# Two fused graph layers: fewer warm-up transposes, W2's sums moved, and a new order of operations in the fill

**Trace summary.** The page is one execution under the profiler, slowest core; times in us unless marked ns, Lnnn a source line. Parts: engine busy times, 40 slices in busy tenths (PEclk is TensorE's granted clock), DMA queues, the critical chain, the costliest instruction groups (busy, mean ns, idle before and its releaser), DMA issues.

```text
span 492.0 us, 10978 instructions
## 1 busy us (share of the span) xinstructions
PE 480.2 (98%) x3264; PEld 442.7 (90%) x3264; DVE 425.1 (86%) x1326; ACT 382.6 (78%) x992; POOL 324.1 (66%) x506
## 2 busy tenths in 40 slices
PE   7899999999999999999999999999999999999986
PEld 6778999999999999999999999999999999999975
DVE  4887888988888988888898888898888899888875
ACT  3858888778887877887877888877788787788762
POOL 5695666667666667766666766666776667776533
PEclk9999999999999999999999999999999999999999
DMA  8534433445543454543334543335454344540001
GB/s 264 165 33 76 95 92 59 71 75 96 95 91 73 54 88 79 96 92 90 60 67 75 96 94 91 71 53 81 89 96 92 84 59 77 77 76 21 23 23 43
DMA packets 48725, 39.75 MB, mean 81 GB/s; under 512 B 10816, under 2 KB 48064, under 8 KB 48704
## 3 DMA queue, kind: packets, MB, share of 16 engines
q1 hardware_dynamic: 48704, 39.50, 42.2%
HBM read 27.27 MB, written 8.39 MB: 72 GB/s over the span
## 4 chain that ended last, share of the span: by engine, by line
PE 91%; DVE 2%; POOL 2%; ACT 2%; issue 1%; DVEq 0%; POOLq 0%; ACTq 0%
PE bank L1058 79%; PE bank L1157 5%; PE bank L1123 3%; PE bank L1117 3%; PE bank L1081 1%; POOL W_lo L347 1%; POOL W2c L342 1%; ACT h L551 0%; ACT W2g L490 0%; DVE g L706 0%; ACT g L535 0%; DVE h_lo L691 0%; DVE gT_lo L691 0%; POOL y L405 0%; ACT h_hi L557 0%
## 5 line engine op out<-in xcount | busy, mean ns | idle before, releaser
L377 POOL TENSOR_TENSOR h_lo<-h,h_hi 128x512 fp32r<-128x512 f32 x29 | 37.5, 1294 | 71.0 <-ACT h_hi L557 71.0
L1058 PE MATMUL bank<-W_hi,gT_hi 128*128 128x256 f32 x256 | 72.5, 283 | 1.1 <-DVE gT_lo L691 1.0
L1058 PE MATMUL bank<-W_lo,gT_hi 128*128 128x256 f32 x256 | 72.4, 283 | 0.0
L1058 PE MATMUL bank<-W_hi,gT_lo 128*128 128x256 f32 x256 | 72.4, 283 | 0.0
L535 ACT ACTIVATE g<-g 128x512 f32<-128x512 f32 x64 | 40.5, 632 | 23.5 <-DVE g L706 23.5
L519 ACT ACTIVATE gT_hi<-bank 128x512 fp32r<-128x512 f32 x64 | 38.5, 601 | 24.7 <-PE bank L1157 24.7
L1058 PE MATMUL bank<-Wab_hi,hT_hi 128*128 128x512 f32 x128 | 53.1, 415 | 1.2 <-DVE hT_lo L726 1.2
L706 DVE SCALAR_TENSOR_TENSOR g<-bank,Dn,b_bc 128x512 f32<-128x512 f32 x64 | 48.1, 751 | 6.5 <-PE bank L1058 3.3
L691 DVE TENSOR_TENSOR uT_lo<-bank,uT_hi 128x512 fp32r<-128x512 f32 x32 | 22.1, 692 | 35.2 <-ACT uT_hi L523 35.2
L1058 PEld LDWEIGHTS bank<-W_hi,gT_hi 128*128 128x128 f32 x256 | 49.0, 191 | 3.2 <-issue 1.9
L1058 PE MATMUL bank<-Wab_lo,hT_hi 128*128 128x512 f32 x128 | 50.5, 395 | 0.0
(11 more groups left out here) (133 smaller groups left out, 1759.1 us busy)
## 6 DMA issues: line engine op xcount, KB each, us to landing
x_s<-x SPq DMA_DIRECT2D x32, 256.0 KB, 2.9
xT_s<-xT SPq DMA_DIRECT2D x32, 256.0 KB, 3.0
adjT_s<-adjT SPq DMA_DIRECT2D x32, 256.0 KB, 2.7
out<-y SPq DMA_DIRECT2D x31, 256.0 KB, 2.2
mean_bc<-mean_row SPq DMA_DIRECT2D x29, 128.0 KB, 6.3
WabT_raw<-WabT SPq DMA_DIRECT2D x2, 256.0 KB, 4.8
W2T_raw<-W2T SPq DMA_DIRECT2D x1, 512.0 KB, 6.1
W1T_raw<-W1T SPq DMA_DIRECT2D x1, 512.0 KB, 6.3
```

The source lines that it names most:

```text
L377: pool.tensor_tensor(h2_lo[:, :, :], h2[:, :, :], h2_hi[:, :, :].bitcast(F32), ALU.subtract).then_inc(h2_lo_ready, 1)
L1058: i = pe.matmul(out_[:, 0:rhs.shape[-1]], lhsT, rhs, start=n == 0, stop=n == len(pairs) - 1)
```

**Timings so far.**

| quantity | before |
|---|---|
| median of 3 runs | 496.42 us (495.34 to 496.82) |
| time of the profiled execution | 494.06 us |
| its span in the profile | 492.0 us |
| TensorE (PE) busy | 480.2 us, 98% |
| VectorE (DVE) busy | 425.1 us, 86% |
| ScalarE (ACT) busy | 382.6 us, 78% |
| GpSimd (POOL) busy | 324.1 us, 66% |
| granted TensorE clock | 1.0 of full speed |

**Computes.**

```python
def _L0_gnn_ref(x, adj, W):
    deg = jnp.sum(adj, axis=-1, keepdims=True)
    agg = jnp.einsum('bij,bjf->bif', adj, x) / jnp.maximum(deg, 1e-6)
    return jax.nn.relu(jnp.einsum('bnf,of->bno', jnp.concatenate([x, agg], axis=2), W))

def hypergraph_conv(x, adj, W, b):
    H = (adj != 0).astype(x.dtype)
    w = adj.reshape(N, -1)[:, :C]                      # first row of adj
    xw = jnp.einsum('ncd,hd->nch', x, W)
    Dn = jnp.einsum('nce,ne->nc', H, w);  Dn = jnp.where(Dn > 0, 1.0 / Dn, 0.0)
    Be = H.sum(axis=1);                   Be = jnp.where(Be > 0, 1.0 / Be, 0.0)
    m = Be[:, :, None] * jnp.einsum('nce,nch->neh', H, xw)
    return Dn[:, :, None] * jnp.einsum('nce,neh->nch', H, m) + b

def _L1_gnn_ref(x, adj, W1, b1, gamma, beta, W2, b2):  # 256 -> 512 -> 256
    h = layer_norm(jax.nn.relu(hypergraph_conv(x, adj, W1, b1)), gamma, beta)
    return hypergraph_conv(h, adj, W2, b2) + x

h = jnp.maximum(_layernorm(x, axis=-1), 0.0)
x = x + _L0_gnn_ref(h, adj, L0_gnn_W)
h = jnp.maximum(_layernorm(x, axis=-1), 0.0)
x = x + _L1_gnn_ref(h, adj, ...)
```

**Patch.** TensorE runs 12 transposes instead of 28 ahead of the first mean, and 22 instead of 14 behind it. `w2_sums` moves from between the first QV and R to behind A of g0, and the wait for Wab's low halves moves into QV. Both low halves of Wab are now formed by VectorE, behind hT's low half. ScalarE takes hT's high half ahead of Wab's, and V ahead of B's high half. GpSimd takes norm2 ahead of the third rstd, and splits y's first sum into `x1_b2` and `y_part`. What was the special first step of TensorE, ScalarE and GpSimd is now written out in their fills with a new order. Two PSUM buffers and some waits are changed to suit.

```diff
         ps_q = [bank[7], bank[6]]
-        ps_mean, ps_cb = bank[6][:, 0:F], bank[4][:, 0:F]
-        ps_mean1 = [bank[i][:, 0:N] for i in (6, 0, 2)]
+        ps_mean, ps_cb = bank[6][:, 0:F], bank[7][:, 0:F]
+        ps_mean1 = [bank[i][:, 0:N] for i in (6, 0, 6)]
         def z_T(g):
...
-            def wab_low():
-                pool.wait_ge(wab_hi_ready, 1)
-                pool.tensor_tensor(Wab_lo[:, 0, :], WabT_raw[:, 0, :], Wab_hi[:, 0, :].bitcast(F32),
-                                   ALU.subtract).then_inc(wab_ready, 1)
             def w2_centre(o):
...
-            def y_part(g):
+            def x1_b2(g):
                 pool.wait_ge(x1_ready, g.count(1))
...
+            def y_part(g):
                 pool.wait_ge(x1b_ready, g.count(1))
...
                 if first.exists:
+                    x1_b2(first)
                     y_part(first)
             def fill():
...
                 rstd_1(g0)
-                wab_low()
                 adj_low(g0)
...
                 w1_low()
-                rstd_1(g2)
                 norm2(g0)
                 adj_low(g1)
+                rstd_1(g2)
                 pool.wait_ge(w2g_ready, 1)
...
                 pool.wait_ge(rows_loaded, 16 * (1 + NC))
+                x1_b2(g0)
+                w2_low()
                 y_part(g0)
-                w2_low()
+                norm2(g1)
+                rstd_1(g3)
+                adj_low(g2)
+                rstd_3(g0)
+                w_low(g2)
+                x1_b2(g1)
+                y_part(g1)
             def rstd_last(c):
...
                 q_low(z1)
+                x1_b2(z2)
                 y_part(z2)
...
-            run(pool, step, [fill, lambda: step(g0)], drain)
+            run(pool, step, [fill], drain)
...
         def _(act):
...
                         q_high(done, c)
-                elif b.exists:
-                    w2_high()
-                if ahead.exists and done.exists:
+                if ahead.exists:
                     hT_high(ahead)
...
                     A_high(first, 0)
+                round_from_adj(b)
+            def round_from_adj(b):
+                first, ahead = b.plus(1), b.plus(2)
                 if ahead.exists:
...
             def fill():
+                hT_high(g0)
                 wab_high(0)
                 wab_high(1)
-                hT_high(g0)
                 adj_high(g0)
...
                 Q_copy(g0, 0)
-                B_high(g0)
                 V_high(g0, 1)
                 Q_copy(g0, 1)
+                B_high(g0)
                 hT_high(g1)
                 w1_high()
-                mean_copy()
                 adj_high(g1)
...
                 A_high(g0, 1)
+                w2_scale()
+                mean_copy()
+                h_2(g0)
+                h2_high(g0)
                 V_high(g1, 0)
                 Q_copy(g1, 0)
-                w2_scale()
-                h_2(g0)
-                h2_high(g0)
                 V_high(g1, 1)
...
                 B_high(g1)
+                uT_high(g0)
                 hT_high(g2)
+                w2_high()
+                A_high(g1, 0)
+                round_from_adj(g0)
             def drain():
...
-            run(act, step, [fill, lambda: step(g0)], drain)
+            run(act, step, [fill], drain)
...
         def _(dve):
-            def wab_low():
-                dve.wait_ge(wab_hi_ready, 2)
-                dve.tensor_tensor(Wab_lo[:, 1, :], WabT_raw[:, 1, :], Wab_hi[:, 1, :].bitcast(F32),
+            def wab_low(k):
+                dve.wait_ge(wab_hi_ready, k + 1)
+                dve.tensor_tensor(Wab_lo[:, k, :], WabT_raw[:, k, :], Wab_hi[:, k, :].bitcast(F32),
                                   ALU.subtract).then_inc(wab_ready, 1)
             def low_half(ready, count, out_, whole, hi, lo_ready):
...
                 centre_xT(g0)
-                wab_low()
                 hT_low(g0)
+                wab_low(0)
+                wab_low(1)
                 stats_1(g1)
...
                 V_low(g0, 0)
+                V_low(g0, 1)
                 centre_xT(g1)
-                V_low(g0, 1)
                 stats_1(g2)
...
                 aggr_2(g0)
+                A_low(g0, 0)
+                A_low(g0, 1)
                 stats_1(g3)
                 aggr_1(g3)
-                A_low(g0, 0)
-                A_low(g0, 1)
                 H_T(g1)
...
                 V_low(g1, 1)
-                centre_xT(g2)
                 B_low(g1)
                 uT_low(g0)
+                centre_xT(g2)
                 degrees(g1)
                 deg_rec(g1)
+                aggregate(g1)
                 dve.wait_ge(rows_loaded, 16 * (1 + NC))
...
                 conv1(g0, 0)
-                aggregate(g1)
+                hT_low(g2)
                 conv1(g0, 1)
                 residual(g1)
-                hT_low(g2)
                 stats_2(g1)
...
             def cb_sum():
-                pe.wait_ge(A_lo_ready, g0.count(NC, 1))
+                pe.wait_ge(A_lo_ready, g0.count(NC))
                 product(ps_cb, [(beta_s[:, o:o + 1].to_broadcast([P, P]), W2T_raw[:, o, :])
...
             def mean_row(g):
...
                 if g.off == 2:
-                    pe.wait_ge(x1_ready, g0.count(1))
+                    pe.wait_ge(w2_mean_ready, 1)
                 for c in range(NC):
...
             def R(g):
...
                 pe.wait_ge(adj_lo_ready, g.count(1))
-                if isinstance(g.round, int) and g.off == 1:
-                    pe.wait_ge(zT_ready, g2.count(1))
                 for c in range(NC):
...
             def A(g, c):
...
                     pe.wait_ge(B_hi_ready, g.count(1))
-                    if isinstance(g.round, int) and g.off == 1:
-                        pe.wait_ge(cb_ready, 1)
+                elif isinstance(g.round, int) and g.off == 1:
+                    pe.wait_ge(cb_ready, 1)
                 for e in range(NC):
...
                         if not g.plus(-1).exists:
-                            pe.wait_ge(w2_mean_ready, 1)
+                            pe.wait_ge(zT_ready, g2.count(1))
                         elif g.last:
...
             def QV(g):
                 pe.wait_ge(hT_lo_ready, g.count(1))
+                if not g.plus(-1).exists:
+                    pe.wait_ge(wab_ready, NC)
                 if g.plus(-1).exists and not (isinstance(g.round, int) and g.off == 1):
...
-            def step(b):
+            def round_from_R(b):
                 done, first, ahead = b.plus(-1), b.plus(1), b.plus(2)
-                if b.exists:
-                    uT(b)
                 if first.exists:
...
+            def step(b):
+                uT(b)
+                round_from_R(b)
             def fill():
                 pe.wait_ge(const_ready, 1)
-                warm_up(28)
+                warm_up(12)
                 mean_row(g0)
-                warm_up(14)
-                pe.wait_ge(wab_ready, 2)
+                warm_up(22)
                 QV(g0)
                 mean_row(g1)
-                w2_sums()
                 R(g0)
...
                 A(g0, 1)
+                w2_sums()
                 QV(g1)
...
                 cb_sum()
+                uT(g0)
+                round_from_R(g0)
             def drain():
...
-            run(pe, step, [fill, lambda: step(g0)], drain)
+            run(pe, step, [fill], drain)
 def kernel(x, adj, L0_gnn_W, L1_gnn_W1, L1_gnn_b1, L1_gnn_gamma, L1_gnn_beta, L1_gnn_W2, L1_gnn_b2):
```

**Forecast.** The prediction took the kernel's time as TensorE's work plus the holes at its start. Gains of 1.1 (first product), 0.5 (W2's sums) and 0.8 us (GpSimd's order) sum to 2.4 us, giving 494.0 us, range 492.5 to 495.6.

**Effect.** New time over old: 0.9951, so close to no change.

The kernel takes 492.53 us (median of 6 runs, 492.15 to 493.16) against 495.06 us for the kernel before in the same comparison (6 runs, 494.68 to 496.82): ratio 0.9951, 95% interval 0.9933 to 0.9970. That is 2.5 us faster, with 0.9 us to either side. Three of the six runs of the kernel before took 495.34 to 496.82 us and the other three 494.68 to 494.79, so the gain is probably nearer 2 us than 2.5. The profiled executions differ by 1.63 us (492.43 against 494.06), their spans by 1.7 us (490.3 against 492.0).

What follows compares the result with a forecast made beforehand.

Steps and rivals of the forecast that it cites:

- TensorE has no holes behind the fill: From about 50 us on TensorE is busy 10.00 of 10.00 us, so fill savings reach the end almost whole.
- the early mean alone gains only what Wab lets through: At the fill's start: mean 1.9 to 2.3 us earlier, but Wab limits the first product to 8.7 from 9.83, 1.1 us.
- taking W2's sums out from behind the first product: Behind the first product: the work only moves, but the chain to h2 starts earlier, closing about 0.5 us of holes.
- the unfavourable case: Fill: slow transposes hold the first product until about 10.5, a 1 us hole where W2's sums stood; about 498 us.
- GpSimd's order adds another 0.8 us: Fill: norm2 ahead of rstd and adj_low, W2's low half ahead of y's sum, remove 0.8 us at h2 and transposes.
- The forecast's list of holes, 3.2 us: TensorE's fill: 1.20 us ahead of the first product, 1.2 for h2's low half, 0.8 for relu before the second transpose.
- 12 transposes might leave TensorE slow: Start: TensorE stays at its slow pace, so 22 transposes at up to 0.25 us hold the first product until about 10.5.

**Why the gain was forecast well and its parts were not.**

The main cause of the gain, 2.5 us by the medians and 1.7 us by the two traces: two chains of nearly equal length lead to the second graph's product uT (uT of g1), and the change shortens both. uT is the product of a graph's A and of h2, its first layer's normalised result, which waits for GpSimd's small operations norm2. Before, TensorE was ready for it at 39.11 us and stood 0.43 us for GpSimd's chain (W2's centring and low halves, y's sums, rstd, adj_low, norm2) until 39.54. After, TensorE is ready at 37.32, h2's low half ends at 36.58 + 0.69 = 37.27 and uT starts at 37.40. Put back GpSimd's old order alone and the kernel takes 494.48 us against 494.40 for the kernel before, with a new 1.72 us wait for that chain. Give GpSimd's new order to the kernel before and it takes 493.91 us against 494.60: the 0.43 us hole at uT of g1 closes, the earlier ones stay, and the ratio (0.9969 to 1.0001) isn't clear of noise. A gain on one chain alone stops at the other.

Each of these kernels is set against the kernel before as timed beside it (494.40 or 494.60 us).

The time itself, 494.0 us, was forecast 1.5 us too long, because it was counted down from the first three runs of the kernel before (median 496.42 us); all six have a median of 495.06. The forecast gain of 2.4 us is what met the measured 2.5.

Point by point:

- **That TensorE has no holes behind the fill, so a gain in the fill goes to the end almost whole: mostly right.** The lead was 2.14 us at uT of g1 (39.54 to 37.40), 2.13 at the transposes of the next graph (62.52 to 60.39), 1.77 at those after (77.04 to 75.27) and 1.7 in the spans. About 0.35 us is given back; of that some 0.2 us at uT of g3, which starts at 67.14 as GpSimd's low half of h2 ends at 67.08. With GpSimd's old order put back, a lead of 0.35 us at uT of g1 was lost whole by uT of g4.
- **That the early mean alone gains only what Wab lets through, 1.1 us at the first product: the mechanism right, the size off.** The traces show 0.77 us (9.83 to 9.06), mainly because Wab's high halves began at 6.85 instead of 6.54, with the load, and 0.14 us more passed between the last low half and the product. With the numbers of transposes alone changed, the kernel took 494.44 us against 494.40: in its trace hT's high half still stood behind Wab's on ScalarE, at 7.90 us. With the whole start put back into the kernel after, it took 492.99 us against 494.40, so the start is about 0.7 us of the 2.5 by the ratios (0.9965 beside 0.9951), whose intervals overlap.
- **That taking W2's sums out from behind the first product closes 0.5 us of the holes at h2: wrong.** It is worth nothing that the runs show. With the sums put back alone, the first product to uT of g1 took 28.31 us, against 28.34 with them moved, and the time was 492.78 us against 494.40. The wait of 0.8 us at the first h2 did go, but 1.29 us opened ahead of R (the product with the adjacency matrix), where the sums had stood. The step that failed was to count the closed hole and leave the opened one to the unfavourable case alone.
- **That GpSimd's order adds another 0.8 us: wrong as a term of a sum.** It is a second path. Undone, it takes the whole gain; alone, it gives 0.48 us at uT of g1. Its gain isn't GpSimd's order alone either: the chain starts behind h2's low half of the first graph, at 23.00 instead of 23.72 us, and of the 2.67 us moved out of it (rstd and adj_low) 1.4 us came through: its norm2 ends at 34.11 instead of 36.23 us, and 0.72 of that is the earlier start. From uT of the first graph, where the lead was 0.72 us (23.61 to 22.89), to uT of g1 the lead grew by 1.42 us, not 0.8. It was 1.21 at R of g1, 1.44 at the next product of Wab, 1.71 at W2's product of g0 and 2.14 at uT of g1. So besides the 0.43 us hole at uT of g1 it grew on TensorE's side, at holes that the forecast did not price: 0.32 us for zT ahead of R of g1, from which the change moves the wait to a later product, and about 0.25 us ahead of W2's product of g0, which started at 36.00 just behind A_lo of g1 (35.49 + 0.41 = 35.90). The forecast's list of holes, 3.2 us, left out this wait for zT and one of 0.53 us for A_lo.
- **That 12 transposes might leave TensorE slow and the first product wait for the other 22: it did not happen.** The 22 behind the mean took 3.49 us and were done by 8.56, 0.50 us ahead of the first product. It was close in another execution with the same start (W2's sums put back): there they took 3.81 us and ended at 8.96, just as the first product began.

So 1.1 + 0.5 + 0.8 = 2.4 us met a lead of 0.77 - 0.05 + 1.42 = 2.14 us at uT of g1: the sum came out by luck, because one term was too small and two too large. The two parts that the traces separate are the start (0.77 us at the first product) and the order behind it. With start and sums put back, the order alone still took the stretch from the first product to uT of g1 from 29.71 to 28.39 us, and the kernel took 493.36 us against 494.60. Within that order, ScalarE's, VectorE's and TensorE's parts were not tried one by one; that they matter follows from GpSimd's order alone giving 0.48 of the 1.32 us.

**What to carry to other kernels.**

Where a chain of waits runs over a helper engine, find how far behind it the bottleneck engine's own path ends: that difference (here 0.43 us), not the chain's length, is what a shorter chain alone can gain, and a shorter own path alone can lose everything to the chain. On an engine with a queue of small work, put what the next long product waits for ahead of what is only needed later: here GpSimd's order alone, undone, opened a wait of 1.72 us. Filler work moved out of a hole leaves the hole; count it on the other side of the sum.

**What the runs showed of the hardware.**

VectorE and GpSimd held each other up on operations with two SBUF inputs, and the one that started second lost, also where it was 0.15 us or less behind. In the kernel before VectorE came first:

```profile
9.01 0.68 DVE L726 SCALAR_TENSOR_TENSOR hT_lo<-zT,hT_hi 128x512 fp32r<-128x512 f32 x1
9.16 1.67 POOL L372 TENSOR_TENSOR adj_lo<-adjT_s,adj_hi 128x512 fp32r<-128x512 f32 x1 [0.63 <-ACT adj_hi L541]
```

With the transposes alone changed GpSimd came first, at 9.11 us: its adj_low took 1.26 us and VectorE's hT_lo 1.76, and the first product started at 11.06 instead of 9.83. In the new start hT_lo ran at 6.77 us (0.69 us) and adj_low only at 9.01, so the two did not meet. The Trainium skill (GPSIMD Engine Reference, Specifications) says that GpSimd's SBUF interfaces are shared with VectorE and that there is contention with VectorE instructions of two SBUF inputs; these traces agree, with 0.68 against 1.76 us.

With the old start put back into the kernel after, TensorE stood idle for 2.88 us ahead of its first product, behind the same collision (adj_low at 9.52 us, hT_lo at 9.54 and 1.78 us long), and its granted clock was 0.57 on average in the 3.62 us that followed, near the lower of its two levels (1.2 of 2.4 GHz). The two stretches (length, then busy time of PE, PEld, DVE, ACT and POOL, granted clock, DMA share, GB/s):

```profile
8.50:11.38 2.88, 0.00 (x0) 0.00 (x0) 2.88 (x3) 0.94 (x2) 1.84 (x2) 1.00 1.08 349
11.38:15.00 3.62, 3.62 (x9) 2.83 (x10) 2.32 (x13) 0.84 (x2) 2.10 (x4) 0.57 1.07 316
```

A 128x512 product then showed 0.63 us instead of 0.39, and R of g0 began 6.11 us behind the first product (17.49 - 11.38) instead of 4.54 (13.60 - 9.06). Such a wait doesn't always do this: with the transposes alone changed, TensorE stood idle for 2.49 us at the same place and the clock stayed at 1.00 in the 2.94 us that followed. In the kernel after the wait was 0.50 us, with GpSimd's old order put back 1.39 us, and the clock stayed at 1.00 in both.

Of the executions whose mean clock is on record, 8 of 81 with the old start (28 and 14 transposes, Wab's high halves first) show 0.995 to 0.997 and took 2.2 to 2.9 us more than the median of their kernel, against none of 26 with the new start, which are too few to show that it prevents this.
